# A four-layer graph network on one core: stage seams merged, last message adds moved into the last layer

### What is the reference?

```python
edge_index = stack([src, dst])                       # 5000 edges sorted by dst, 10000 nodes, 512 features
h = maximum(layernorm(x), 0)
x = x + gin(h)       # agg = segment_sum(h[src], dst); h2 = relu(bn(((1+eps)*h + agg) @ W1 + b1))
                     # -> relu(bn(h2 @ W2 + b2)), added to h; bn over all 10000 nodes
h = maximum(layernorm(x), 0)
x = x + gcn2(h)      # two rounds of segment_sum((h @ W)[src] * norm, dst) + b, self loops, relu between
h = maximum(layernorm(x), 0)
x = x + paths(h)     # 64 products of 32-wide slices of h[src] and edge_attr, summed by dst
h = maximum(layernorm(x), 0)
x = x + messages(h)  # segment means of h[src]-attr by dst and h[dst]-attr by src, three folded
                     # weights, prelu
```

### Which lines change?

The change has four parts. (1) `complete_and_load` is gone: each segment sum copies every tile's last row into an SBUF tile, sums these with one matmul at its end, and loads the next weight while it runs; the next stage adds the sums with one scatter-add ahead of its first gathers, and splits the weight at its own start. (2) The batch norm of a GIN product is pooled chunk by chunk behind the last statistics, with its coefficients in the same block. (3) The first tiles of a next stage are loaded before the stage ends: z of group 0 during the up product, u of groups 0 to 3 in the down product; W2 is loaded and split during the up product, on ScalarE and GpSimd. (4) The message stage ends without the adds of its last group and without the end sums; the last layer issues them on GpSimd, and loads its first four side groups behind them.

```diff
 # sum_segments
                 edge_groups(a, prepare, body)          # body also waits kept[par]
+                a.wait_ge(cut_added, 1)
+                nc.scalar.copy(t.cut_sum[:], psum[0][0:ET, :]).then_inc(cut_ready, 1)
...
                 edge_groups(pe, start, body)
+                for par in range(2):
+                    pe.wait_ge(kept[par], 16 * GT * (EG // 2))
+                pe.wait_ge(copied, tile_done(EG - 1, GT - 1))
+                nc.tensor.matmul(psum[0][0:ET, :], t.cut_same[q][:], ends[:], start=True, stop=True).then_inc(cut_added, 1)
...
-                    sp.wait_ge(copied, tile_done(g, GT - 1))
+                    for k in range(GT):
+                        sp.wait_ge(copied, tile_done(g, k))
+                        sp.dma_start(ends[g * GT + k:g * GT + k + 1, :], out[P - 1:P, par, k, :]).then_inc(kept[par], 16)
                     sp.dma_start(table[DS(g * GR, GR), :].rearrange("(k p) d -> p k d", p=P), out[:, par]).then_inc(stored[par], 16)
+                    if g == 2:
+                        sp.dma_start(raw, weights).then_inc(w_loaded, 16)
 # gin_up and gcn
-        complete_and_load(nc, t, "upw", [(0, t.seg_in)], [(w1.rearrange("(c p) n -> p c n", p=P), wh[:], wl[:])])
...
+def add_cut_rows(nc, pl, t, landed):
+    nc.gpsimd.indirect_dma_start(out=t.seg_in, out_offset=bass.IndirectOffsetOnAxis(ap=t.cut_dest[0][:, 0:1], axis=0),
+                                 in_=t.cut_sum[:], in_offset=None, compute_op=ALU.add).then_inc(landed, 16)
+    pl.wait_ge(landed, 16)
...
+                split_weights(nc, v, pool.w1_raw, wh[:], wl[:], 2, w_halved, w_split)
 # gin_up
+                    if isinstance(g, int) and g == 1:
+                        sp.dma_start(pool.w2_raw, w2.rearrange("(c p) n -> p c n", p=P)).then_inc(next_loaded, 16)
+                    if isinstance(g, int) and g == NG - GT:
...
+                        sp.dma_start(pool.z[:, 0], t.y1[0]).then_inc(z_loaded, 16)
...
+                        if tail:
+                            v.wait_ge(measured, HC * g + m + HC + 1)
+                            batch_norm_pool(nc, v, bn, stats, m)
...
+                        if tail:
+                            nc.scalar.copy(pool.w2_high[:, m], pool.w2_raw[:, m]).then_inc(next_halved, 1)
...
+                for m in range(HC):
+                    pl.wait_ge(next_halved, m + 1)
+                    nc.gpsimd.tensor_tensor(pool.w2_low[:, m], pool.w2_raw[:, m], pool.w2_high[:, m].bitcast(F32), ALU.subtract).then_inc(next_split, 1)
 # gin_down
-        batch_norm_coefficients(nc, t, up_stats, g1, be1, coef, HC, "bn1", [(w2.rearrange("(c p) n -> p c n", p=P), wh[:], wl[:])])
...
+                sp.sem_inc(loaded[0], 16)
+                load_z(1, 1, GR)
...
+                for par in range(2):
+                    sp.wait_ge(split, HC * (NG + par) + HC)
+                    sp.wait_ge(stored[par], 32)
+                    for half in range(2):
+                        sp.dma_start(pool.u[:, 2 * par + half], t.y2[2 * par + half]).then_inc(u_loaded, 16)
 # sum_messages, gpsimd
+                        if g - BEHIND == ALL - 1:
+                            continue
...
-                pl.wait_ge(added, 32 * ET)
-                add_cut_sum(nc, pl, t, cut, table)
+                pl.wait_ge(added, 16 * GT * (ALL - 1))
 # last_layer, sync and gpsimd
                 for j in range(4):
-                    load(j, j, False)
+                    load_group(sp, x[:, j], rows, j, False, loaded[j])
...
+                sp.wait_ge(summed, 16 * (GT + 1))
+                for j in range(4):
+                    load_side(j, j, False)
...
+                for k in range(GT):
+                    if k == 2:
+                        pl.wait_ge(summed, 32)
+                    nc.gpsimd.indirect_dma_start(out=sides, out_offset=bass.IndirectOffsetOnAxis(ap=t.node[1][:, ET - GT + k:ET - GT + k + 1], axis=0),
+                                                 in_=out[:, 1, k, :], in_offset=None, compute_op=ALU.add).then_inc(summed, 16)
+                pl.wait_ge(summed, 64)
+                nc.gpsimd.indirect_dma_start(out=sides, out_offset=bass.IndirectOffsetOnAxis(ap=t.cut_node[0][:, 0:1], axis=0),
+                                             in_=cut_rows, in_offset=None, compute_op=ALU.add).then_inc(summed, 16)
+                pl.wait_ge(summed, 16 * (GT + 1))
```

More of the change, by code:

```diff
@@ L870, in add_cut_sum, with split_weights, sum_segments @@
     pl.wait_ge(c.landed, 16)
[L873 to L877, removed]
-        v.wait_ge(halved, n + 1)
[L879 to L914, removed]
+def split_weights(nc, v, raw, high, low, parts, halved, done):
+    for n in range(parts):
+        chunks = slice(n * raw.shape[1] // parts, (n + 1) * raw.shape[1] // parts)
+        nc.vector.tensor_copy(high[:, chunks], raw[:, chunks]).then_inc(halved, 1)
+    for n in range(parts):
+        chunks = slice(n * raw.shape[1] // parts, (n + 1) * raw.shape[1] // parts)
+        v.wait_ge(halved, n + 1)
+        nc.vector.tensor_tensor(low[:, chunks], raw[:, chunks], high[:, chunks].bitcast(F32), ALU.subtract).then_inc(done, 1)
+def sum_segments(nc, t, rows, table, name, normed, weights, raw, times=None, first=False):
     q = 0
@@ L929, in sum_segments @@
         out = sb("out", [P, 2, GT, D])
+        ends = sb("ends", [ET, D])
         psum = [ctx.enter_context(nc.psum_tensor(f"{name}_ps{i}", [P, D], F32)) for i in range(8)]
@@ L934, in sum_segments @@
         gathered, stored = [sem(f"gathered{s}") for s in range(SLOTS)], [sem(f"stored{p}") for p in range(2)]
+        kept, w_loaded, cut_added, cut_ready = [sem(f"kept{p}") for p in range(2)], sem("w_loaded"), sem("cut_added"), sem("cut_ready")
         relued, widened, summed, copied = (sem(s) for s in ("relued", "widened", "summed", "copied"))
@@ L1054, in column_loads, with make_pool, gin_up @@
         eng.dma_start(dst[:, n, :], vec.rearrange("(c p) -> p c", p=P), allow_slow_non_contiguous=True).then_inc(sem, 16)
-def gin_up(nc, t, x, eps, w1, b1, stats):
+def make_pool(nc, ctx):
+    pool = Tables()
+    with ExitStack() as shared:
+        pool.agg, pool.h = (shared.enter_context(nc.sbuf_tensor(f"pool_{n}", [P, 2, GT, D], F32)) for n in ("agg", "h"))
+    pool.w2_high, pool.w2_low = (ctx.enter_context(nc.sbuf_tensor(f"pool_{n}", [P, HC, D], F32R)) for n in ("high", "low"))
+    pool.z = ctx.enter_context(nc.sbuf_tensor("pool_z", [P, 2, HC, GR], F32))
+    pool.w1_raw = pool.z[:, 0].rearrange("p c n -> p (c n)").rearrange("p (c n) -> p c n", c=DC)
+    pool.w2_raw = pool.z[:, 1]
+    pool.u = pool.z[:].rearrange("p a (b c) n -> p (a b) c n", b=2)
+    return pool
+def gin_up(nc, t, x, eps, b1, stats, g1, be1, coef, w2, pool):
     with ExitStack() as ctx:
@@ L1135, in combine @@
                     v.wait_ge(gathered[par], 64 * i + 16 * tiles)
-                    v.wait_ge(own_ready, 1)
+                    if isinstance(g, int) and g == 0:
+                        v.wait_ge(consts, 32)
+                        nc.vector.tensor_scalar(own[:], own[:], 1.0, None, ALU.add).then_inc(own_ready, 1)
+                        v.wait_ge(own_ready, 1)
                     for k in range(tiles):
@@ L1250, in body @@
                     product(g, par, tail, range(HALF, HC))
+                pe.wait_ge(w_split, 2)
                 node_groups(pe, turn, body)
[L1255 to L1264, removed]
[L1266 to L1302 removed]
@@ new lines, in make_batch_norm, with sb, batch_norm_pool @@
+def make_batch_norm(nc, ctx, name, chunks):
+    bn = Tables()
+    def sb(what, shape):
+        return ctx.enter_context(nc.sbuf_tensor(f"{name}_{what}", shape, F32))
+    bn.gb, bn.mv = sb("gb", [P, 2, chunks]), sb("mv", [P, chunks, 2])
+    bn.root, bn.half = sb("root", [P, chunks]), sb("half", [P, chunks])
+    bn.loaded, bn.pooled, bn.rooted, bn.step = (nc.alloc_semaphore(f"{name}_{s}") for s in ("loaded", "pooled", "rooted", "step"))
+    bn.chunks = chunks
+    return bn
+def batch_norm_pool(nc, v, bn, stats, m):
+    nc.vector.bn_aggr(bn.mv[:, m, :], stats[:, m].rearrange("p g s -> p (g s)")).then_inc(bn.pooled, 1)
@@ new lines, in batch_norm_root, with batch_norm_coefficients, link @@
+def batch_norm_root(nc, a, t, bn):
+    a.wait_ge(bn.pooled, bn.chunks)
+    nc.scalar.activation(bn.root[:], bn.mv[:, :, 1], ACT.Sqrt, bias=t.eps[:]).then_inc(bn.rooted, 1)
+def batch_norm_coefficients(nc, v, bn, coef):
+    n = [0]
+    def link(ins):
+        n[0] += 1
+        ins.then_inc(bn.step, 1)
+        v.wait_ge(bn.step, n[0])
+    v.wait_ge(bn.rooted, 1)
+    v.wait_ge(bn.loaded, 32)
+    link(nc.vector.reciprocal(bn.root[:], bn.root[:]))
+    finish_rsqrt(nc, link, bn.root[:], bn.half[:], bn.mv[:, :, 1], LN_EPS)
+    link(nc.vector.tensor_tensor(coef[:, 0, :], bn.gb[:, 0, :], bn.root[:], ALU.mult))
+    link(nc.vector.tensor_tensor(bn.half[:], bn.mv[:, :, 0], coef[:, 0, :], ALU.mult))
+    link(nc.vector.tensor_tensor(coef[:, 1, :], bn.gb[:, 1, :], bn.half[:], ALU.subtract))
@@ L1516, in _ @@
```

(64 more changed lines are left out.)

148 lines of the change are left out of this document (52 added, 96 removed).

### Where does the old version spend its time?

The page is one execution under the profiler, slowest core; times in us unless marked ns, Lnnn a source line. Parts: engine busy times, 40 slices in busy tenths (PEclk is TensorE's granted clock), DMA queues, the critical chain, the costliest instruction groups (busy, mean ns, idle before and its releaser), DMA issues. The chain is left out here.

```text
span 3042.0 us, 38322 instructions
## 1 busy us (share of the span) xinstructions
PE 2530.1 (83%) x11495; PEld 1979.9 (65%) x11495; DVE 1893.2 (62%) x4257; ACT 1148.2 (38%) x1910; POOL 976.9 (32%) x959
## 2 busy tenths in 40 slices
PE   7758999994999997445699957998699399994999
PEld 3326888883888886432477726776466288883887
DVE  7556766674645445335688706776787366655887
ACT  2253444442434342337355531111222244433554
POOL 0232111102754001304333153221523456652443
PEclk8779999997999998568799978999799699997999
DMA  3366666655889763997777487996644568865774
GB/s 119 107 233 232 219 218 215 216 202 178 310 321 381 283 223 129 406 358 250 246 233 227 146 288 274 303 301 225 223 98 84 127 139 176 168 112 174 246 248 160
DMA packets 268878, 669.27 MB, mean 220 GB/s; under 512 B 29162, under 2 KB 32433, under 8 KB 255532
## 3 DMA queue, kind: packets, MB, share of 16 engines
q1 hardware_dynamic: 162096, 366.12, 33.9%
q0 software_dynamic: 65840, 178.53, 23.4%
q10 hardware_dynamic: 40800, 122.89, 10.4%
HBM read 383.05 MB, written 284.39 MB: 219 GB/s over the span
## 5 line engine op out<-in xcount | busy, mean ns | idle before, releaser
L154 PE MATMUL down_ps<-down_zh,down_wl 128*128 128x512 f32 (+1 forms) x640 | 249.9, 390 | 17.5 <-DVE down_zl L1578 17.5
L154 PE MATMUL gcn_rps<-gcn_wh,gcn_al 128*128 128x512 f32 x632 | 252.0, 399 | 10.7 <-DVE gcn_al L1809 10.5
L154 PE MATMUL up_yps<-up_ah,up_wl 128*128 128x512 f32 (+1 forms) x640 | 250.4, 391 | 1.4 <-DVE up_al L1149 1.4
L155 PE MATMUL down_ps<-down_zl,down_wh 128*128 128x512 f32 (+1 forms) x640 | 249.8, 390 | 0.0
L156 PE MATMUL down_ps<-down_zh,down_wh 128*128 128x512 f32 (+1 forms) x640 | 249.7, 390 | 0.0
L155 PE MATMUL gcn_rps<-gcn_wl,gcn_ah 128*128 128x512 f32 x632 | 247.7, 392 | 0.0
L156 PE MATMUL gcn_rps<-gcn_wh,gcn_ah 128*128 128x512 f32 x632 | 247.7, 392 | 0.0
L156 PE MATMUL up_yps<-up_ah,up_wh 128*128 128x512 f32 (+1 forms) x640 | 247.6, 387 | 0.0
L155 PE MATMUL up_yps<-up_al,up_wh 128*128 128x512 f32 (+1 forms) x640 | 245.4, 383 | 0.0
L1571 DVE CAST down_zh<-down_z 128x512 fp32r<-128x512 f32 (+1 forms) x160 | 68.9, 434 | 212.9 <-PE down_ps L156 195.0
L1857 ACT CAST gcn_ah<-gcn_tps 128x512 fp32r<-128x512 f32 x158 | 84.1, 597 | 289.8 <-PE gcn_tps L1890 289.6
(11 more groups left out here) (422 smaller groups left out, 6385.7 us busy)
## 6 DMA issues: line engine op xcount, KB each, us to landing
y<-up_y ACTq DMA_DIRECT2D x38, 1024.0 KB, 3.9
down_z<-y SPq DMA_DIRECT2D x19, 2048.0 KB, 11.6
sides<-down_const SPq DMA_DIRECT2D x20, 1024.0 KB, 12.9
seg_a<-gcnseg_out SPq DMA_DIRECT2D x20, 1024.0 KB, 6.0
up_x<-in_x SPq DMA_DIRECT2D x19, 1024.0 KB, 5.3
x<-up_x SPq DMA_DIRECT2D x19, 1024.0 KB, 4.2
y<-down_y ACTq DMA_DIRECT2D x19, 1024.0 KB, 4.8
out_x<-x SPq DMA_DIRECT2D x19, 1024.0 KB, 19.3
```

The lines of the kernel that those rows point to most:

```text
L154: nc.tensor.matmul(out, wl, ah, start=first, stop=False)
L155: nc.tensor.matmul(out, wh, al, start=False, stop=False)
```

### What were the times without the change?

| what | value |
|---|---|
| median of 3 runs | 3035.26 us |
| profiled execution: time, span | 3043.93 us, 3042.0 us |
| TensorE busy | 2530.1 us, 83% |
| VectorE, ScalarE, GpSimd busy | 62%, 38%, 32% |
| mean granted TensorE clock | 0.905 |
| last TensorE work of GIN down, first of GIN output | 1191.4 us, 1216.1 us |
| GCN 0: cut rows fetched, first combine | 1450.9 us, 1475.2 us |
| GCN 1: cut rows fetched, first combine | 1821.6 us, 1844.4 us |

### Did it help?

New time over old: 0.9747, so faster.

| what | before | after |
|---|---|---|
| median | 3035.41 us (3035.05 to 3035.78, 4 runs) | 2958.22 us (2957.13 to 2960.41, 4 runs) |
| ratio | | 0.9747 [0.9734, 0.976] |
| profiled execution: time, span | 3043.93 us, 3042.0 us | 2958.03 us, 2955.9 us |
| TensorE, VectorE, ScalarE, GpSimd busy | 83, 62, 38, 32% | 85, 64, 39, 33% |
| mean granted TensorE clock | 0.905 | 0.918 |

The account below looks back on a forecast made before the run. Products bound inside stages; at the seams, chains of loads, small vector steps and block ends keep TensorE waiting. Savings of 33+13+9+7+12+19 = 93 us gave 2942 us, range 2920 to 2972.

Parts of the forecast that it names:

- Up to down product, 33 us less: Between up and down product: early z, W2's halves and chunk-wise batch norm put the first product near 721 us; 33 us less.
- Down product to GIN output, 12 us less: Between down product and output stage: a batch-norm block of 6 us goes and four groups of u are already in; 12 us.
- First segment sum to up product, 13 us less: After the first segment sum: one scatter-add in the next block replaces rewriting the cut rows, 210.3 to about 225; 13 us less.
- The scatter-add's "about 6 us": After the first segment sum: the scatter-add takes about 6 us, beside the first x load and the weight split.
- The two GCN seams, 9 and 7 us less: At both GCN seams: the same chain as after the first segment sum, with half the weight; 9 and 7 us less.
- Last layer, 19 us less: From messages into last layer: x, weights and turns start near 2741 us, side loads wait until near 2765; 19 us less.
- four row banks cover part of: In the last layer: four row banks cover part of the side loads' wait for five serial adds, within the 19 us.
- Inside the stages the products bound, "and the change leaves those alone": Inside the stages: the products set the time and the change leaves them alone; no gain was put there.
- The way to the other side: the row copies cost 4 us a group, 120 us in all: In the segment sums: single-row copies delay 30 groups by 4 us each, 120 us added, 3062 us; chance of slower 0.04.

### Why the time came out 16 us above the forecast

The forecast was 2942 us in a range of 2920 to 2972, and 2958.2 us were measured. Its largest terms held: **about half of the gain comes from the seams around the GIN products. With their batch norms, the W2 load and split, and the late first loads put back, the kernel took 39 us more, of the 77 us won; leaving out only the early loads of z and u cost 17 of these.** Of the other terms the GCN seams gained nothing and the last layer half, and one gain that no term foresaw stood in for them: the down product ran 10 us faster. So it is partly luck that the total is nearer than the steps; without that gain the time would have been 2968 to 2971 us, just inside the range.

- *Up to down product, 33 us less.* The step went from 42.5 to 13.1 us: 29.4 less, by the stated mechanism. By the runs and their traces 14.2 us are the merged batch norm and weight, 7.1 the early z, and 8.1 the z load standing first in its block, an order that the forecast had not told apart. The 4 us missing lie behind the coefficients: these took 2.7 us, as forecast, but the block's end took 5.5 us more and the vector steps up to the first product 3.7, where the forecast left under 5 us for both.
- *Down product to GIN output, 12 us less.* The step lost 12.8 us, and the output stage 3.8 more. Early u is worth 8.1 of the step and 2.4 of the stage; the batch norm was priced too high (about 6 us; the remaining 4.4 of the step).
- *First segment sum to up product, 13 us less.* The forecast's own terms, 14.7 us of rewriting (210.3 to 225) less 6 for the scatter-add, make 9 and not 13; no row gives the other 4. Sum and step together won 7.8 us. The scatter-add's "about 6 us" was right (6.1). Two things missed. Four single-row copies per group push the last store back by 2.9 us (from 1.2 to 4.2 us after the sum's last product), and the sum itself took 68.0 us instead of 65.1. And the block that the scatter-add replaced cost less than I took it for once the weight was out of it: with that block put back and the weight still loaded during the sum, this place took 101.1 us against 99.5 with the scatter-add.
- *The two GCN seams, 9 and 7 us less.* This step failed: in the traces before and after, 1.1 less and 3.2 more (in three more kernels with the new seams they took 32.8 to 33.2 and 31.2 to 31.9 us, against 34.5 and 30.7 before). I carried the scatter-add's price over from the first sum, where one x load runs beside it. Here further 1 MB loads are issued right behind it (at GCN 0 three, from 0.2 to 1.5 us behind it), and it takes 9.6 and 10.0 us; with those loads held back it took 5.2 us at both. With that and one copy per group instead of four, the seams were 4.2 and 5.5 us shorter. The Trainium skill, "DMA: Bandwidth & Descriptors", section "Queues, rings and completion order", says that each DMA engine takes turns, packet by packet, between the queues with work for it; these numbers agree with a small transfer that shares the engines with large ones. Across all three sums the new handling of the cut rows shows no gain: with the old blocks back the kernel took 0.9746 [0.9725, 0.9767] of the time before, against 0.9747 [0.9734, 0.976].
- *Last layer, 19 us less.* The start came 21.0 us earlier, but the layer's products then took 10.8 us longer: 10.2 net, and 9.7 with this part of the change alone. The failed step is that "four row banks cover part of" the wait for the side loads, which the five adds hold back. They cover two tiles' products, not four. VectorE stands 11.45 us at the first side add; ScalarE waits for that sum before it goes on to the next group's second tile; and TensorE, whose order has that tile's turn (its transpose) ahead of the third tile's products, stops for 9.3 us. Without the five adds VectorE's wait was 1.1 us and the kernel 10.6 us faster.
- *Inside the stages the products bound, "and the change leaves those alone".* The second half failed, in the kernel's favour: the down product went from 437.7 to 427.7 us with the same instructions. Two unused tiles put into the kernel before, which bring its operands to their new places in SBUF (and shift the other tiles allocated behind them), gave 428.3 us there, and 13 us off the whole time (ratio 0.9956 [0.9939, 0.9974]).
- *The way to the other side: the row copies cost 4 us a group, 120 us in all.* It did not happen. The three sums changed by +2.9, +0.2 and -2.3 us, so the copies cost little inside a sum; what shows is the late last store at its end.

The account: 39 us from the merged GIN seams, 10 from the last layer, 10 to 13 from operand places, and by the traces about 8 from the order of the z load and about 11 from weights loaded during the sums (6 at the first, 3 and 2 at the others, read with the old cut-row blocks put back), less 3 for the scatter-adds. That is 75 to 78 us of 77. By their intervals the first three are known to 4 to 7 us each, so part of that closeness is chance. The 8 and the 11 are differences between traces of single executions; no run isolated them.

### What carries over to other kernels?

At a seam, move what doesn't depend on the last result (weights and their splits, statistics of finished chunks, first tiles) under the stage before, and put the first load that the next stage needs at the head of its queue. Before hoisting a load, ask which small transfer on the critical path it will run beside, and let the large ones wait for it. Work deferred into the next stage is hidden only until the first in-order engine that reads its result: count how many tiles the others can do before they need that engine.

### What did the hardware show that was not expected?

The pace of TensorE hung on where its operands lie in SBUF. The same fp32r products of 128x512, with no wait between them and a granted clock of 0.99 to 1.00, had a median of 393 ns in one placement and 389 in the other, and a stage of 1920 products, 1824 of them of that shape, took 437.7 or 428.3 us. The faster placement starts 32 bytes off multiples of 64, the slower one on them, but that offset is not shown to be the cause: in the same kernel the up product's operands moved off those multiples as well, with their distances from one another kept, and it took 468.9 us against 467.4. In the down product W2's halves and z's halves also came to lie 128 bytes further apart; whether that is the cause was not tried. Under "SBUF — State Buffer", section "Operand start alignment", the Trainium skill says that an operand may start at any multiple of its element size: both placements meet that rule, and here one of them cost 2.2% of the stage.

A scatter-add of 40 rows took 5.2 us from issue to the next use with one load of 1 MB issued ahead of it, and 9.6 and 10.0 us with several more issued just behind it. At the end of a sum four copies of one row from SBUF to SBUF held their queue for 3.34 us; one copy of four rows took 0.60 us.
